# A layer of cross attention and mixture-of-experts on one core: down products three items behind, longer register reads, and stores moved behind later loads

## The chip, the core and the metric

The kernel runs on one core of a Trainium2 chip. The metric is the time of the whole program on the device, in microseconds (us). Five engines work side by side and are tied by semaphores: TensorE (PE in the profile, its weight loads PEld, its sequencer's own work PEldq), VectorE (DVE), ScalarE (ACT), GpSimd (POOL) and SyncE (SP), which here only issues DMAs.

## The reference

```python
x = x + xattn(layernorm(x), ctx, ctx, mask, ...)      # 32 x 128 tokens of 128, 16 heads of 8
x = x + ffn(layernorm(x), ...)

def ffn(h):
    rw = route(h)                  # 64 experts, top 8 of the 4 best of 8 groups, weights scaled by 2.5
    expert_out = vmap(lambda g, u, d: (silu(h @ g.T) * (h @ u.T)) @ d.T)(Wg, Wu, Wd)   # inner size 88
    routed = einsum('eth,te->th', expert_out, rw)
    shared = (silu(h @ Sg.T) * (h @ Su.T)) @ Sd.T                                      # inner size 176
    return routed + shared
```

All is float32; products are made on TensorE from float16 pairs (high and low half), three matmuls for one product.

## The kernel before

The 4096 tokens are eight chunks of 512. Attention takes the first 395 us or so and is not touched, except that its last chunk but one also makes the tables for the sparse half. The feed-forward part treats the chunks in two ways. Chunks 4 to 7 are **dense**: all 64 experts are worked out for every token, as 44 blocks of 128 hidden rows and 2 for the shared expert, weighted by the expanded routing weights. Chunks 0 to 3 are **sparse**: each token's row is scattered (by GpSimd, indirect DMA) to slots of its 8 experts, 128 tiles of 256 slots, each tile of one expert. A **group** is two tiles, 512 slots.

A list `ORDER` of 256 items n sets the order on every engine: 8 shared items, 60 dense ones, then 64 groups with a dense item behind every eighth group (`MIXED` of them, 7), then the dense rest. `N_LAST` is the item behind the last group. For each item the engines do the following.

- TensorE, `front(n)`: gate and up products into banks n % 2 and 2 + n % 2 of PSUM; six 128x512 matmuls for a dense item (lines 1671 to 1673), twelve 128x256 for a group (1736 to 1738). Then `back(n - 2)`: the down product of two items before; three matmuls (again 1671 to 1673, reading `q_st` and `k_st`), or twelve small ones for a group (1755 to 1757).
- ScalarE: `silu(n)` (899), `high(n - 1)`, the float16 high half of the hidden rows (905), the copy of even groups' down products (915).
- VectorE: silu times up (1219, or 1226 where there is no routing weight), the low half of n - 1 (1231), times the routing weight (`hidden`, 1241), the copy of odd groups' down products (1252). The float32 hidden rows `h_f`, and their halves `h_hi` and `h_lo`, have two turns each, n % 2.
- GpSimd: from `N_LAST` on the low half of the odd dense items (674), and the gathers (685): 128 indirect DMAs that fetch each token's eight result rows, spread over the items up to NI - 14, the first one behind the stores of all groups. ScalarE weighs the rows (922), VectorE adds them (1312, 1317).
- SyncE: `load_group` (478), a transposing DMA that brings a group's rows into one of four buffers, once the up product four groups before is done; `store_group` (485), which stores a copied down product. Its program for them is one queue:

```python
for g in range(NGR):
    if g + XB < NGR:
        load_group(g + XB)
    store_group(g)
```

Which expert a tile belongs to is known only on the device. TensorE reads the column offsets of its tiles' experts into registers, for `READ` = 8 groups at a time, from two rows of `off_i` (times 88 for gate and up, times 128 for down), in `read_offsets` (1804). In front of group 0, 8, 16 and so on it is one item ahead.

Of the kernel before, what the change touches and what calls it, by code (L numbers as in the profile page):

```python
# [59 lines left out]
MIXED = 7  # L60
# [11 lines left out]
READ = 8  # L72
# [17 lines left out]
def build(nc, x, ctx_in, mask, wq, wk, wv, wo, bq, bk, bv, bo, gate_w, gate_b,  # L90
          w_all, consts, sel, onehot, lists, tables, ranks, out):
    ctx = ExitStack()
    with ctx:
# [56 lines left out]
        steps = lists_s[0:NE, 256 + 3 * NE:256 + 3 * NE + 2]  # L150
# [3 lines left out]
        off_f = tables_s[0:2, 0:NT]  # L154
# [4 lines left out]
        off_i = sb("off_i", [2, NT], I32)  # L159
# [59 lines left out]
        h_hi, h_lo = (st.rearrange("p k j t -> p k (j t)") for st in (q_st[:, :, :, :], k_st[:, :, :, :]))  # L219
# [106 lines left out]
        def row_weighing(n):  # L326
            return spread(n, N_LAST + 10, NI - 2, ST * TK)
# [72 lines left out]
        def _(sp):  # L400
# [112 lines left out]
        def _(pool):  # L513
# [157 lines left out]
            def low(n):  # L671
                low_waits(pool, n)
                at = rows_of(n), n % 2
                g.tensor_tensor(h_lo[at[0], at[1], :], h_f[at[0], at[1], :], h_hi[at[0], at[1], :],  # L674
# [14 lines left out]
            for n in range(NI):  # L689
# [8 lines left out]
                for e in spread(n, N_LAST + 1, NI - 14, ST * TK):  # L698
                    gather(e // TK, e % TK)
# [3 lines left out]
        def _(act):  # L703
# [125 lines left out]
            def chunk(c, prev, nxt):  # L829

                for u in range(NU):
                    copy_rows(c, u)
                    if isinstance(c, int) and c == NC - 2:
# [8 lines left out]
                        if u == 6:  # L842
                            copy_sums("offsets", off_f, slice(0, 2), slice(0, NT), s_of, 1)
# [57 lines left out]
            def high(n):  # L901
                rows, k = rows_of(n), n % 2
                act.wait_ge(s_h, n + 1)
                wait(act, s_d, n - 1)
                a.activation(h_hi[rows, k, :], h_f[rows, k, :], ACT.Copy).then_inc(s_hh, 1)  # L905
# [18 lines left out]
            for n in range(NI + 2):  # L924
# [16 lines left out]
                if n >= 2:  # L941
                    m2, j2 = dense_at(n - 2)
                    if j2 == RB - 1:
                        y_copy(m2, n - 2)
                    if grouped(n - 2) and nth(n - 2, "group") % 2 == 0:
                        slot_rows(nth(n - 2, "group"))
# [5 lines left out]
        def _(dve):  # L952
# [275 lines left out]
            def low(n):  # L1228
                low_waits(dve, n)
                k = n % 2  # L1230
                v.tensor_tensor(h_lo[:, k, :], h_f[:, k, :], h_hi[:, k, :], ALU.subtract).then_inc(s_hlv, 1)  # L1231
# [88 lines left out]
            for n in range(NI):  # L1320
                for e in row_weighing(n):
                    if e % TK == TK - 1:
                        for part in range(4):
                            combining.setdefault(min(n + 1 + part, NI + 1), []).append((e // TK, part))

            for n in range(NI + 2):
# [33 lines left out]
                if grouped(n - 2) and nth(n - 2, "group") % 2:  # L1360
                    slot_rows(nth(n - 2, "group"))
# [6 lines left out]
                if nth(n - 2, "shared") is not None and nth(n - 2, "shared") % RS == RS - 1:  # L1368
                    add_shared(nth(n - 2, "shared") // RS)
                if n >= 7 and dense_at(n - 7)[1] == RB - 1:  # L1370
                    output(dense_at(n - 7)[0])
# [6 lines left out]
        def _(pe):  # L1378
# [149 lines left out]
            def find_offsets(done, place=MAIN):  # L1528
                wait(pe, s_c2, 1)
                wait(pe, place[1], done)  # L1530
                t.matmul(place[0][0:2, 0:NT], steps, passed[:, :], start=True, stop=True).then_inc(s_of, 1)
# [178 lines left out]
            def down(n, block, start=False, stop=False):  # L1710
                wait_low(pe, n)
                split_product(bank(6), bass.ds(2 * WC + down_place(block) * 128, 128), h_hi[:, n % 2, :], h_lo[:, n % 2, :],
# [28 lines left out]
            def group_down(n, firsts):  # L1741
# [8 lines left out]
                for q in range(CB):  # L1750
                    out_ = slot_bank(g % 2)[:, q * 128:(q + 1) * 128]
                    first = q // HS * SL + q % HS
                    h, l = (st[0:EI, k, first:first + HS * 127 + 1:HS] for st in (h_hi, h_lo))
# [6 lines left out]
            def shared_down(n):  # L1760
# [5 lines left out]
                for b in range(CB):  # L1766
                    out_ = bank(4 + c % 2)[:, b * 128:(b + 1) * 128]
                    h, l = (st[:, n % 2, b * 128:(b + 1) * 128] for st in (h_hi, h_lo))
# [5 lines left out]
            def front(n):  # L1774
# [10 lines left out]
            def back(n):  # L1785
# [13 lines left out]
            def read_offsets(first):  # L1799
# [104 lines left out]
```

## Time and profile before

| | us |
|---|---|
| three runs | 954.99, 964.87, 965.48 (median 964.87) |
| the profiled execution | 963.94 |
| its span, first to last instruction | 962.1 |
| TensorE busy, mean granted clock | 837.1 (87%), 0.963 |
| VectorE, ScalarE, GpSimd busy | 728.7, 548.5, 506.7 |

Stages are told by their time from the span's start. The groups run from 506 to 691.4 us. A gap is idle time of an engine just before an instruction, with what ended it ("<-"); "issue" means that the engine's own sequencer was late. A busy matmul row includes some 0.17 us in which the next one already overlaps.

### The profile page before, as it was taken

To read this page: it belongs to the slowest core of one execution; us is meant where nothing else is said; L and a number is where in the kernel's file an instruction comes from. 1 tells how busy PE (TensorE), PEld (TensorE's weight loads), DVE (VectorE), ACT (ScalarE), POOL (GpSimd) and SP (SyncE) were. 2 spreads that over 40 slices of the span, in tenths; PEclk is the share of its full clock that TensorE was granted. 3 is DMA by queue.
4 is the path that set the end of the run, shared out by engine and by line. 5 is a ranking of instruction groups with operands and counts; after the bars stand their busy time and mean duration, and the time that the engine had idled before them with its cause. 6 is when DMAs were issued, how large, how long until landed. Compare 5 with 4: busy or idle time off the path is not lost.

```text
span 962.1 us, 23367 instructions
## 1 busy us (share of the span) xinstructions
PE 837.1 (87%) x8125; PEld 532.0 (55%) x8125; DVE 728.7 (76%) x1497; ACT 548.5 (57%) x1022; POOL 506.7 (53%) x609
## 2 busy tenths in 40 slices
PE   4988888898887987799998888888789989899896
PEld 2555555555564654345456787788644444454453
DVE  1456687867768678999987787676578888889886
ACT  3655545555554446455665455565456766666664
POOL 6245637556563666777770000000078888888862
PEclk9999999979989899999999999999999999999998
DMA  5044627263521227111118888888411121111100
GB/s 155 13 133 136 177 60 203 55 171 109 145 56 61 97 67 128 49 49 48 50 61 161 179 178 176 176 201 190 137 42 40 36 58 40 37 48 50 47 25 22
DMA packets 160854, 93.01 MB, mean 97 GB/s; under 512 B 86454, under 2 KB 155254, under 8 KB 160502
## 3 DMA queue, kind: packets, MB, share of 16 engines
q1 hardware_dynamic: 152566, 74.95, 31.6%
q0 software_dynamic: 8192, 16.79, 6.1%
q8 instruction: 59, 0.97, 0.4%
q14 instruction: 37, 0.30, 0.1%
HBM read 28.01 MB, written 46.92 MB: 78 GB/s over the span
## 4 chain that ended last, share of the span: by engine, by line
PE 33%; DVE 6%; POOL 5%; DMA 5%; issue 5%; ACT 2%; SPq 1%; POOLq 0%; DVEq 0%; ACTq 0%
PE ps L1671 8%; PE ps L1673 7%; PE ps L1672 7%; DMA xrow<-slot_rows_in 5%; POOL k_st L674 3%; PE ps L1736 2%; POOL stage L685 2%; PE ps L1737 2%; PE ps L1738 2%; DVE w_in L1241 2%; ACT q_st L905 2%; DVE k_st L1231 2%; DVE v_z L1219 1%; PE ps L1755 1%; PE ps L1757 1%
## 5 line engine op out<-in xcount | busy, mean ns | idle before, releaser
L899 ACT ACTIVATE v_z<-ps 128x512 f32<-128x512 f32 (+1 forms) x256 | 152.6, 596 | 189.9 <-PE ps L1673 121.2
L674 POOL TENSOR_TENSOR k_st<-w_in,q_st 128x512 f16<-128x512 f32 x59 | 68.9, 1167 | 218.2 <-ACT q_st L905 204.3
L905 ACT ACTIVATE q_st<-w_in 128x512 f16<-128x512 f32 (+1 forms) x256 | 159.8, 624 | 38.9 <-DVE w_in L1241 37.0
L618 POOL DMA_INDIRECT slot_rows_in<-xrow,idx x128 | 132.5, 1035 | 38.2 <-issue 38.2
L1219 DVE TENSOR_TENSOR v_z<-v_z,ps 128x512 f32<-128x512 f32 x176 | 120.1, 682 | 36.9 <-PE ps L1673 34.9
L685 POOL DMA_INDIRECT stage<-slot_rows_out,idx x128 | 129.6, 1012 | 34.4 <-issue 28.6
L1671 PE MATMUL ps<-x2t_hi,w_hi 128*128 128x512 f16 x384 | 145.9, 380 | 1.8 <-issue 1.8
L1672 PE MATMUL ps<-x2t_lo,w_hi 128*128 128x512 f16 x384 | 145.8, 380 | 0.0
L1673 PE MATMUL ps<-x2t_hi,w_lo 128*128 128x512 f16 x384 | 145.7, 379 | 0.0
L1231 DVE TENSOR_TENSOR k_st<-w_in,q_st 128x512 f16<-128x512 f32 x197 | 135.1, 686 | 7.5 <-issue 6.4
L995 DVE TENSOR_REDUCE negmax<-ps 128x8 bf16<-128x1024 f32 x64 | 78.3, 1223 | 65.3 <-PE ps L1443 60.0
L1241 DVE TENSOR_TENSOR w_in<-v_z,ps 128x512 f32<-128x512 f32 x176 | 119.9, 681 | 1.9
L1226 DVE TENSOR_TENSOR w_in<-v_z,ps 88x512 f32<-88x512 f32 (+1 forms) x80 | 54.6, 682 | 59.1 <-PE ps L1738 47.6
L1671 PE MATMUL ps<-q_st,w_hi 128*128 128x512 f16 x184 | 71.0, 386 | 32.2 <-POOL k_st L674 21.9
L1736 PE MATMUL ps<-xrow,w_hi 128*88 128x256 f16 x256 | 73.2, 286 | 27.3 <-DMA xrow<-slot_rows_in 14.7
L786 ACT ACTIVATE p_s<-ps 128x1024 f32<-128x1024 f32 x64 | 65.5, 1024 | 14.5 <-PE ps L1476 12.5
L1737 PE MATMUL ps<-xrow,w_hi 128*88 128x256 f16 x256 | 72.5, 283 | 0.0
L1738 PE MATMUL ps<-xrow,w_lo 128*88 128x256 f16 x256 | 72.4, 283 | 0.0
L1671 PEld LDWEIGHTS ps<-x2t_hi,w_hi 128*128 128x128 f16 x384 | 51.2, 133 | 38.2 <-issue 2.8
L1672 PE MATMUL ps<-k_st,w_hi 128*128 128x512 f16 x184 | 70.0, 380 | 0.0
L1673 PE MATMUL ps<-q_st,w_lo 128*128 128x512 f16 x184 | 70.0, 380 | 0.0
L1673 PEld LDWEIGHTS ps<-x2t_hi,w_lo 128*128 128x128 f16 x384 | 51.0, 133 | 32.0 <-issue 0.3
(204 smaller groups left out, 1757.3 us busy)
## 6 DMA issues: line engine op xcount, KB each, us to landing
slot_rows_in<-zeros SPq DMA_DIRECT2D x16, 1024.0 KB, 9.0
w_in<-w_all_dram SPq DMA_DIRECT2D x48, 184.0 KB, 3.4
slot_rows_out<-x2tf SPq DMA_DIRECT2D x16, 256.0 KB, 2.7
slot_rows_out<-xn SPq DMA_DIRECT2D x16, 256.0 KB, 2.6
slot_rows_out<-o_t SPq DMA_DIRECT2D x16, 256.0 KB, 2.8
slot_rows_out<-v_st SPq DMA_DIRECT2D x16, 256.0 KB, 3.6
stage<-x_dram SPq DMA_DIRECT2D x8, 256.0 KB, 3.8
stage<-ctx_dram SPq DMA_DIRECT2D x8, 256.0 KB, 2.8
```

What stands on the lines that cost most here:

```text
L618: g.indirect_dma_start(xs[:, :], bass.IndirectOffsetOnAxis(ap=idx[:, done:done + 1], axis=0), xrow[:, i, :], None).then_inc(s_scat[done % ...
L674: g.tensor_tensor(h_lo[at[0], at[1], :], h_f[at[0], at[1], :], h_hi[at[0], at[1], :], ALU.subtract).then_inc(s_hl, 1)
L685: g.indirect_dma_start(gbuf[:, i % XB, k, :], None, ys[:, :], bass.IndirectOffsetOnAxis(ap=idx[:, done:done + 1], axis=0)).then_inc(s_gat[ ...
L899: a.activation(sg[rows, k, :], bank(k)[rows, :], ACT.Silu).then_inc(s_sg, 1)
L905: a.activation(h_hi[rows, k, :], h_f[rows, k, :], ACT.Copy).then_inc(s_hh, 1)
L1219: v.tensor_tensor(gu[:, k, :], sg[:, k, :], bank(2 + k), ALU.mult).then_inc(s_gup, 1)
L1231: v.tensor_tensor(h_lo[:, k, :], h_f[:, k, :], h_hi[:, k, :], ALU.subtract).then_inc(s_hlv, 1)
L1241: v.tensor_tensor(h_f[:, k, :], gu[:, k, :], bank(4 + r // SB % 2), ALU.mult).then_inc(s_h, 1)
L1671: t.matmul(out, w_hi[:, w_at], a, start=start, stop=False)
L1672: t.matmul(out, w_hi[:, w_at], b, start=False, stop=False)
L1673: return t.matmul(out, w_lo[:, w_at], a, start=False, stop=stop)
L1736: t.matmul(out_, expert(w_hi, base, firsts[i]), a, start=True, stop=False)
```

## The change

Four things are done together. (1) `back` runs three items behind `front` (`LAG` = 3), and everything that follows a down product moves with it; the high and low halves get four turns (`TURNS` = 4), the two new ones in `sel_s`, which attention no longer needs. The float32 rows stay at two turns. (2) One table row of expert numbers is read in place of two rows of offsets, for 16 groups at a time, and the multiplications by 88 and 128 are made where the number is used. (3) SyncE stores group g - 2 behind the load of group g + 4. (4) Six dense items stand among the groups, not seven; row weighing and gathers begin and end an item or so elsewhere.

```diff
-MIXED = 7
+MIXED = 6
-READ = 8
+READ = 16
+STORE_LAG = 2
+LAG = 3
+TURNS = 4
...
-        h_hi, h_lo = (st.rearrange("p k j t -> p k (j t)") for st in (q_st[:, :, :, :], k_st[:, :, :, :]))
+        h_hi, h_lo = ([st[:, k].rearrange("p j t -> p (j t)") for st in pair for k in range(TURNS // 2)]
+                      for pair in ((q_st, sel_s[:, 0:2]), (k_st, sel_s[:, 2:4])))
...
-            return spread(n, N_LAST + 10, NI - 2, ST * TK)
+            return spread(n, N_LAST + 12, NI - 2, ST * TK)
...
-            wait(eng, s_d, n - 1)
+            wait(eng, s_d, n - TURNS + 1)
...
-            for g in range(NGR):
+            for g in range(NGR + STORE_LAG):
                 if g + XB < NGR:
                     load_group(g + XB)
-                store_group(g)
+                if g >= STORE_LAG:
+                    store_group(g - STORE_LAG)
...
-                for e in spread(n, N_LAST + 1, NI - 14, ST * TK):
+                for e in spread(n, N_LAST + LAG, NI - 13, ST * TK):
                     gather(e // TK, e % TK)
...
-            for n in range(NI + 2):
+            for n in range(NI + LAG):
...
-                    group_gate_and_up(n, [offsets[g * TG + i, 0] for i in range(TG)])
+                    group_gate_and_up(n, [offsets[g * TG + i] * EI for i in range(TG)])
...
-                    group_down(n, [offsets[g * TG + i, 1] for i in range(TG)])
+                    group_down(n, [offsets[g * TG + i] * D for i in range(TG)])
...
-                for k, size in enumerate((EI, D)):
-                    _, values = nc.values_load_multi_w_load_instructions(
-                        off_i[k:k + 1, first:first + READ * TG], engines=[mybir.EngineType.PE],
-                        min_val=0, max_val=size * (NE - 1),
...
-                    for i in range(READ * TG):
-                        offsets[first + i, k] = values[i]
+                _, values = nc.values_load_multi_w_load_instructions(
+                    off_i[0:1, first:first + READ * TG], engines=[mybir.EngineType.PE], min_val=0, max_val=NE - 1,
...
+                for i in range(READ * TG):
+                    offsets[first + i] = values[i]
...
-                if n >= 2:
-                    back(n - 2)
+                if n >= LAG:
+                    back(n - LAG)
```

## Rows read from the trace of the kernel before

**Rows 1.** Stages: length; busy PE, PEld, DVE, ACT, POOL; clock, DMA share, GB/s.

```profile
395.00:420.00 25.00, 19.43 (x86) 9.84 (x85) 23.69 (x58) 11.65 (x19) 19.51 (x19) 1.00 0.15 48
420.00:505.00 85.00, 84.94 (x385) 43.74 (x383) 77.64 (x124) 51.66 (x86) 65.33 (x63) 1.00 0.17 53
506.00:691.40 185.40, 156.48 (x1591) 142.36 (x1592) 129.19 (x247) 99.68 (x176) 0.00 (x0) 0.95 0.82 179
...
700.30:928.50 228.20, 207.84 (x935) 109.69 (x933) 196.30 (x309) 151.35 (x321) 189.10 (x179) 1.00 0.16 43
928.50:962.10 33.60, 26.10 (x112) 12.89 (x109) 24.30 (x40) 18.10 (x38) 8.19 (x8) 0.90 0.06 18
```

**Rows 2.** Waits, 506 to 691.4 us: waiter, releaser, us in total, times, longest.

```profile
PE ps L1736 <- DMA xrow<-slot_rows_in: 14.7, 11, 2.4
PE ps L1736 <- issue: 12.4, 6, 2.4
```

**Rows 3.** The register loads (line 1804): duration ns min, median, max.

```profile
L1804 PEldq TENSOR_LOAD <-off_i x16: 1101/1107/1426, 505.0 to 663.0; - x16
```

**Rows 4.** TensorE in order of time, two of its gaps.

```profile
507.63 0.40 PE L1671 MATMUL ps<-x2t_hi,w_hi 128*128 128x512 f16 x1 [1.81 <-issue]
...
574.61 0.30 PE L1736 MATMUL ps<-xrow,w_hi 128*88 128x256 f16 x1 [2.02 <-DMA xrow<-slot_rows_in]
```

**Rows 5.** A window at half clock, the first of six.

```profile
528.70:532.00 3.30, 3.30 (x24) 3.10 (x23) 2.12 (x4) 1.06 (x2) 0.00 (x0) 0.50 0.32 69
```

**Rows 6.** SyncE in order of time around two loads, and the matmul that waits for group 11.

```profile
534.23 0.36 SPq L485 DMA_DIRECT2D slot_rows_out<-o_t  x1
534.63 1.28 SPq L478 DMA_TRANSPOSE xrow<-slot_rows_in  x1
...
539.54 0.30 PE L1736 MATMUL ps<-xrow,w_hi 128*88 128x256 f16 x1 [1.69 <-DMA xrow<-slot_rows_in]
...
564.80 1.37 SPq L478 DMA_TRANSPOSE xrow<-slot_rows_in  x1
...
570.72 2.66 SPq L478 DMA_TRANSPOSE xrow<-slot_rows_in  x1
...
574.05 1.28 SPq L478 DMA_TRANSPOSE xrow<-slot_rows_in  x1
```

**Rows 7.** Waits, 700 to 929 us.

```profile
POOL stage L685 <- issue: 28.6, 111, 0.3
PE ps L1671 <- POOL k_st L674: 19.5, 29, 1.0
POOL k_st L674 <- issue: 7.0, 15, 0.7
```

**Rows 8.** GpSimd in order of time, 844 to 851 us.

```profile
844.16 1.16 POOL L674 TENSOR_TENSOR k_st<-w_in,q_st 128x512 f16<-128x512 f32 x1 [0.44 <-issue]
...
847.99 0.94 POOL L685 DMA_INDIRECT stage<-slot_rows_out,idx  x1 [0.30 <-issue]
848.94 1.18 POOL L674 TENSOR_TENSOR k_st<-w_in,q_st 128x512 f16<-128x512 f32 x1
850.28 1.40 POOL L685 DMA_INDIRECT stage<-slot_rows_out,idx  x1 [0.16 <-issue]
```

**Rows 9.** TensorE's sequencer, address operations of gate and up: ns min, median, max.

```profile
L1736 PEldq FUSED_REGOPS  x256: 37/46/51, 509.3 to 688.9; - x128
...
L1755 PEldq FUSED_REGOPS  x128: 37/42/42, 514.4 to 695.0; - x128
```

**Rows 10.** DMA: a window of the group stage; group loads, median us to landing.

```profile
560.00:580.00 20.00, 17.58 (x191) 16.27 (x192) 17.05 (x37) 11.93 (x22) 0.00 (x0) 1.00 0.94 193
...
xrow<-slot_rows_in SPq DMA_TRANSPOSE x64, 3.3
```

**Rows 11.** Waits, 395 to 420 us.

```profile
PE ps L1671 <- DVE k_st L1231: 5.6, 4, 2.1
```

**Rows 12.** The first gather.

```profile
700.37 0.99 POOL L685 DMA_INDIRECT stage<-slot_rows_out,idx  x1 [3.09 <-PE ps L1673]
```

More of the change, by code:

```diff
@@ L842, in chunk @@
                         if u == 6:
-                            copy_sums("offsets", off_f, slice(0, 2), slice(0, NT), s_of, 1)
+                            copy_sums("offsets", off_f, slice(0, 1), slice(0, NT), s_of, 1)
                     if u == 0:
@@ L903, in high @@
                 act.wait_ge(s_h, n + 1)
-                wait(act, s_d, n - 1)
-                a.activation(h_hi[rows, k, :], h_f[rows, k, :], ACT.Copy).then_inc(s_hh, 1)
+                wait(act, s_d, n - TURNS + 1)
+                a.activation(h_hi[n % TURNS][rows, :], h_f[rows, k, :], ACT.Copy).then_inc(s_hh, 1)
             def y_copy(m, n):
@@ L1323, in _ @@
                         for part in range(4):
-                            combining.setdefault(min(n + 1 + part, NI + 1), []).append((e // TK, part))
-            for n in range(NI + 2):
+                            combining.setdefault(min(n + 1 + part, NI + LAG - 1), []).append((e // TK, part))
+            for n in range(NI + LAG):
                 m, j = dense_at(n)
@@ L1359, in _ @@
                     weigh_experts(NC - 1)
-                if grouped(n - 2) and nth(n - 2, "group") % 2:
-                    slot_rows(nth(n - 2, "group"))
+                if grouped(n - LAG) and nth(n - LAG, "group") % 2:
+                    slot_rows(nth(n - LAG, "group"))
                 if grouped(n):
@@ L1367, in _ @@
                         join_weights(step - SC * ROW_STEPS)
[L1368 to L1371, printed above, removed]
+                if nth(n - LAG, "shared") is not None and nth(n - LAG, "shared") % RS == RS - 1:
+                    add_shared(nth(n - LAG, "shared") // RS)
+                if n >= LAG + 5 and dense_at(n - LAG - 5)[1] == RB - 1:
+                    output(dense_at(n - LAG - 5)[0])
                 for i, part in combining.get(n, ()):
@@ L1530, in find_offsets @@
                 wait(pe, place[1], done)
-                t.matmul(place[0][0:2, 0:NT], steps, passed[:, :], start=True, stop=True).then_inc(s_of, 1)
+                t.matmul(place[0][0:1, 0:NT], steps, passed[:, :], start=True, stop=True).then_inc(s_of, 1)
             def find_places(h, done, place=MAIN):
@@ L1752, in group_down @@
                     first = q // HS * SL + q % HS
-                    h, l = (st[0:EI, k, first:first + HS * 127 + 1:HS] for st in (h_hi, h_lo))
+                    h, l = (st[n % TURNS][0:EI, first:first + HS * 127 + 1:HS] for st in (h_hi, h_lo))
                     cols = bass.ds(firsts[q * 128 // SL], D)
@@ L1802, in read_offsets @@
                     pe.wait_ge(s_act, 1)
-                for k, size in enumerate((EI, D)):
-                    _, values = nc.values_load_multi_w_load_instructions(
-                        off_i[k:k + 1, first:first + READ * TG], engines=[mybir.EngineType.PE],
-                        min_val=0, max_val=size * (NE - 1),
-                        skip_runtime_bounds_check_because="sums of the constant steps end at the last expert's columns")
-                    for i in range(READ * TG):
-                        offsets[first + i, k] = values[i]
-            for n in range(NI + 2):
+                _, values = nc.values_load_multi_w_load_instructions(
+                    off_i[0:1, first:first + READ * TG], engines=[mybir.EngineType.PE], min_val=0, max_val=NE - 1,
+                    skip_runtime_bounds_check_because="the count of experts that end at or ahead of a tile, the last left out")
+                for i in range(READ * TG):
+                    offsets[first + i] = values[i]
+            for n in range(NI + LAG):
                 m, j = dense_at(n)
```

32 lines of the change are left out of this document (16 added, 16 removed).

## The prediction

> **What bounds the kernel now.** I read the stages first, as busy time in windows [rows 1]. Up to 505 us this change touches little: from 420 to 505 us TensorE is busy 84.9 of 85 us. The two stages that matter lose time in different ways. In the group stage (506 to 691.4 us, 185.4 us) TensorE is busy 156.5 us and idle 28.9 us, and its mean granted clock is 0.95. In the last stage (691.4 to 962.1 us, 270.7 us) it is idle only in small pieces, 20.4 us of them in the 228.2 us in which GpSimd gathers.
>
> Next, who ended the idle time of the group stage [rows 2]. Two releasers carry it. "Issue", 12.4 us in 6 gaps, is TensorE's own sequencer: before groups 8, 16, ... it reads registers by two loads of 1.1 us each [rows 3], and nothing is issued meanwhile. A seventh such read hides under a DMA label (the 2.02 us gap at 574.61 us), and an eighth, the first, is the 1.81 us ahead of 507.6 us. Eight reads thus cost 12.4 + 1.8 + 2.0 = 16.2 us, 2.0 us each [rows 2, 4]. The transposing loads of slot rows are the other: 14.7 us less that 2.0 is 12.7 us in 10 gaps, the longest 2.4 us [rows 2, 4]. The third loss is the clock: six stretches of 3.4 us at 0.50 (1.2 GHz), five of them right after a register read, one after the 2.4 us gap; the first of them stands in [rows 5]. At half speed such a stretch loses 1.7 us, together 10.2 us.
>
> Why the loads are late is in SyncE's queue [rows 6]. Group 11's load is issued at 534.63 us, right behind the store of group 6 (534.23 us; the stores run behind the loads), and TensorE waits for it until 539.54 us. Load g+5 stands behind store g, and that waits for a down product two items after g's gate and up.
>
> In the gathering stretch the releaser is the low half by GpSimd, 19.5 of TensorE's 20.4 us [rows 7]. But GpSimd itself is nearly full: it waits only 7.0 us there for a high half, and between its gathers there is a 0.30 us pause that each has, whoever waits [rows 7, 8]. So there are two different causes: latency in the group stage, GpSimd's throughput in the last.
>
> **The change part by part.** (1) Register reads. Four reads in place of eight, each of 32 values in one row instead of 16 in each of two. The trace has no read of 32. Bounds: 1.1 us if the load's time doesn't grow with its length, 2.2 us if it does or is split [rows 3]. I take 2.0 us of idle time each, as now, since the nearest row is the same 32 values in two loads. 4 x 2.0 = 8.0, against 16.2: **-8.1 us** (-11.7 at the short end). The Trainium skill (Runtime: NRT & Kernel Launch, Instruction fetch mechanics) says that a register load takes about 200 ns a register. By it a read of 32 is an estimated 6.4 us; the rows have 16 registers in 1.10 us, 69 ns each, so the measurement speaks against it.
>
> The offsets are now multiplied by 88 and by 128 on TensorE's sequencer. Today it works out four addresses a group for gate and up, at 37 to 51 ns, and two more for down [rows 9]. The product may fold into these (0) or add six operations: 6 x 46 ns x 64 = 17.7 us, if none were hidden. They lie beside matmuls (a group's 12 at 128x256 and 12 small ones take 2 us), so I take 0 and keep up to 5 us for the range.
>
> (2) Clock. Of the seven reads in mid-stage five were followed by half clock. Three are left in mid-stage, so about two of those, plus one behind a late load as now: three stretches gone, 3 x 1.7 = **-5 us** (-1.7 to -10).
>
> (3) Loads of slot rows. Load g+5 now stands behind store g-2, whose down product comes three items after its front, that is one item after g's. It was two. Each load is issued one item, 2.0 us, earlier, and a gap averages 1.3 us. By latency alone 12.7 us falls to about 0.5. But the DMA engines have to carry it. They are busy 0.82 of 185.4 us, 152 us in all, or 2.38 us a group [rows 1]; the highest share in 20 us is 0.94 [rows 10]. 152 / 0.94 = 162 us is then the shortest stage that this traffic has shown itself able to go through. SyncE's own queue says the same: in its unbroken stretch four loads and four stores take from 564.80 to 574.05 us, 2.31 us a group, since every fourth load's issue takes 2.7 instead of 1.3 us [rows 6]. Items (1) to (3) and the dense item that leaves would give 185.4 - 8.1 - 5 - 12.2 - 1.9 = 158.2; the DMA bound is later, so the stage is 162: **-23.4 us** in all.
>
> The stores' own waits: SyncE at store g-2 waits less than it did. The copies of the down products (ScalarE and VectorE) move with their product to one item later; queued behind them are the next SiLU and the next gate-times-up, and the down product they wait for is issued ahead of both, as now. The operands' four turns take away waits of the high and low halves for a down product that has long been done; nothing in the rows waited there, 0.
>
> (4) Lag of three. In 395 to 420 us TensorE waits 5.6 us for the low half by VectorE [rows 11]. VectorE is busy 23.7 of 25 us there, so only one item's worth can be lent: **-2 us** (0 to -4).
>
> (5) The gathering stretch. It is now 102 items and 128 gathers, and stays that. GpSimd: 189.1 us busy, about 30 us pauses that the gathers carry, 7.7 us idle ahead of low halves. A low half may now come one item later for TensorE, though not for VectorE: the float32 operand still has two turns, so the hidden product of n+2 waits for the low half of n. That still covers the present pattern, where three gathers between two low halves make TensorE wait (848.94 us: the low half starts as the gather ends) and two make GpSimd wait 0.44 us [rows 8]. GpSimd then runs without a break: 7.7 + 0.8 = -8.5 us. So TensorE's 20.4 us don't all come back.
>
> (6) What surrounds it. The first gather waits for the last group's store to land and starts at 700.37 us, 9.0 us after the groups' fronts end [rows 12]. Three dense fronts now lie ahead of that product instead of two: +2.0, and no half clock there: -0.5. After the last gather (928.5 us) 33.6 us are left; TensorE can be one item further by then (-2.0) and has 1.3 us of small gaps that the lag covers: -3.3. The extra dense item is inside these terms, since GpSimd and not TensorE counts the 102 items. Last stage: +1.5 - 8.5 - 3.3 = **-10.3 us** (-3 to -14).
>
> Sum: -23.4 - 2 - 10.3 = -35.7 us. The profiled execution took 963.9 us (span 962.1), 0.9 us under the median of 964.9 of the runs shown: 963.9 - 35.7 = **928 us**.
>
> **The rivals.** *DMA takes back what the reads give.* The reads are also pauses in which loads catch up. If the 12.7 us of load waits stay, the group stage gains only the clock, part of the reads and the moved item, about 8 us: 963.9 - 8 - 2 - 10.3 = 943.6. For it: DMA at 0.94 where groups follow one another without a read. Against: the median load lands 3.3 us after its issue [rows 10], and even group 11's, needed 4.9 us after its issue, waited 1.69 us for being issued late; two more microseconds cover both.
>
> *The last stage is TensorE's.* If GpSimd's gathers compress (some take 1.40 us, others 0.95 [rows 8]), the 20.4 us come back, and about 5 elsewhere: -25 instead of -10.3, 913 us. Against: the count of gathers and pauses above.
>
> *The last stage gives nothing,* because the two turns of the float32 operand hand GpSimd's delay to VectorE, whose queue is busy 196.3 of 228.2 us [rows 1]. Then the added front costs its 2 us: 963.9 - 23.4 - 2 + 2 = 940.5.
>
> *Slower: the sequencer becomes the bound.* If the multiplication were worked out anew for each of a group's 24 matmuls, 24 x 46 ns = 1.1 us a group, 70.7 us over 64 groups [rows 9]. The rows don't show how far the sequencer runs ahead; I take 0.3 us a group, 20 us, as hidden, an estimate from there being no gaps inside a group now: 928 + 50 = 978. It decides from about 12 such operations exposed a group (35 us). Against: today's six addresses serve 24 matmuls, so addresses are shared.
>
> *A read of 32 costs far more than two of 16.* At three times the present pair, 4 x 4.2 = 17 us more: 945. Nothing in the rows supports growth faster than the number of registers. The rule of the Trainium skill named above would be of this kind.
>
> **How the numbers follow.** Forecast (918 to 938) 0.50; DMA takes back 0.20; last stage nothing 0.11; TensorE's last stage 0.09; read of 32 0.03; slower by the sequencer 0.04; no change at all, by a wait that I don't see, 0.03. A range of 911 to 947 takes in the forecast, the two cases at 940 and 944, the one at 913 and the ends of the bounds, and leaves out some 0.15. Within 1% (9.6 us, about what these runs can tell: the three spread from 955.0 to 965.5) is 954 to 974: 0.05 with the tails of the neighbours. Slower by over 1%: 0.04. Faster by over 1%: 0.91.
>
> **What would show it.** In the changed profile: four reads, their loads' durations (1.1 or 2.2 us); "issue" ahead of the first gate matmul near 8 us; waits for slot rows below 6 us with a DMA share over 0.90 in the group stage; two or three half-clock stretches; a group stage of about 162 us; in the gathering stretch GpSimd without idle time ahead of its low halves, 220 us from first to last gather, and TensorE still waiting for GpSimd, some 12 us. I am wrong if the DMA share rises to 0.95 while load waits stay above 10 us, if the stretch of the gathers falls under 212 us or stays at 228, or if sequencer operations a group grow from six to many and small gaps appear between matmuls of a group.

## The result and the profile after

Before and after, timed by turns on one chip: 965.17 us (median of 4 runs, 954.99 to 968.58) and **916.16 us** (median of 4 runs, 911.25 to 923.83). The ratio is 0.9516 with a 95% interval of 0.9417 to 0.9615. The forecast was 928 us, its band 918 to 938, its range 911 to 947. So the median is 12 us faster than the forecast, just below the band and inside the range. The ratios here and below are of fast runs alone: three of the seven runs of the kernel before that belong to e1 to e4 were in a slower state and are left out of them, though not of the median of 956.8. The profiled execution of the changed kernel is the fastest of its four and took 911.25 us with a span of 909.4 us and a mean granted clock of 0.981, against 963.94, 962.1 and 0.963.

The four stages of the changed kernel, by TensorE's own starts. The columns are stretch, length, busy time with instructions for PE, PEld, DVE, ACT and POOL, granted clock, DMA share, GB/s. The first line is the feed-forward part before the first register read, the second the group stage, the third the step to the first gather, the fourth the gathering stretch.

```profile
346.50:494.20 147.70, 136.80 (x699) 74.62 (x696) 134.16 (x263) 80.57 (x142) 108.12 (x105) 0.99 0.33 67
496.00:644.60 148.60, 142.81 (x1575) 132.61 (x1574) 126.10 (x245) 98.15 (x173) 0.00 (x0) 1.00 1.05 219
644.60:656.20 11.60, 11.60 (x83) 7.54 (x82) 10.17 (x18) 7.85 (x14) 2.32 (x2) 1.00 0.34 115
656.20:878.20 222.00, 208.93 (x937) 109.24 (x936) 208.62 (x307) 146.77 (x320) 185.41 (x177) 1.00 0.17 44
```

The second line stands for the first of [rows 1]. The group stage went from 185.4 to 148.6 us, where I had 162. TensorE's idle time in it fell from 28.9 to 148.60 - 142.81 = 5.8 us. Its busy time fell from 156.5 to 142.8 us: 10.2 us are the clock (now 1.00 over the stage: no stretch at 0.50 is left), about 2 us are the dense item that moved out, and 1.5 us I can't place. The DMA share rose to 1.05.

Who ended the idle time of that stage, and of the gathering stretch (waiting line, releaser: us in total, times, longest). These answer to [rows 2] and [rows 7].

```profile
PE ps L1741 <- DMA xrow<-slot_rows_in: 2.6, 3, 1.5
PE ps L1741 <- DVE w_in L1231: 2.1, 4, 0.7
PE ps L1741 <- issue: 0.7, 1, 0.7
PE ps L1676 <- issue: 0.4, 1, 0.4
```

```profile
POOL stage L690 <- issue: 27.9, 107, 1.3
POOL sel_s L679 <- issue: 3.6, 9, 0.5
...
PE ps L1676 <- POOL k_st L679: 10.5, 21, 1.5
PE ps L1676 <- DVE v_z L1224: 1.4, 5, 0.4
PE ps L1676 <- ACT v_z L904: 0.5, 1, 0.5
```

In the first fence the 14.7 us of slot rows are down to 2.6 us, and the 12.4 us of "issue" to 0.7 us (the 0.4 us answer to the 1.81 us of [rows 4]); two of the four reads now end under VectorE's label, which is told below. In the second, TensorE waits 10.5 instead of 19.5 us for GpSimd's low half, and GpSimd's own wait for a high half is 3.6 instead of 7.0 us. The pause ahead of the gathers (27.9 us) is as it was.

The register loads and the address operations on TensorE's sequencer, in ns (least, median, most), which answer to [rows 3] and [rows 9]:

```profile
L1808 PEldq TENSOR_LOAD <-off_i x4: 2416/2522/2577, 494.2 to 603.9; - x4
...
L1741 PEldq FUSED_REGOPS  x256: 46/46/51, 499.2 to 643.0; - x128
```

A load of 32 registers lasts 2.52 us, somewhat more than two of 1.10. The address operations are 256 for gate and up, as many as before, at 46 ns: the multiplications by 88 and 128 added none.

The end of GpSimd's wait and the first gather, which answer to [rows 12]:

```profile
654.90 1.17 POOL L679 TENSOR_TENSOR k_st<-w_in,q_st 128x512 f16<-128x512 f32 x1 [2.55 <-DVE w_in L1246]
656.21 0.99 POOL L690 DMA_INDIRECT stage<-slot_rows_out,idx  x1
```

It starts 11.6 us after the groups' fronts end, 9.0 before, and now a low half that waits for VectorE stands ahead of it.

**The ledger.** I cut each profiled execution at the same landmarks: the first matmul of the feed-forward part, of the first group, of the first dense front behind the groups, then the start of the first and of the last gather, and the end. All numbers below are us from such traces; medians and ratios are of the timed runs, each against runs of the kernel before on its own chip (whose medians were 965.2, 956.8, 959.4 and 963.4).

| kernel | attention | shared, dense | groups | to gather | gathers | rest | feed-forward | median | ratio (95%) |
|---|---|---|---|---|---|---|---|---|---|
| before | 354.7 | 154.9 | 181.7 | 9.1 | 227.2 | 34.6 | 607.4 | 965.2 | 1 |
| after | 346.5 | 152.8 | 145.2 | 11.7 | 222.0 | 31.2 | 562.9 | 916.2 | 0.952 (0.942 to 0.962) |
| e1 lag two | 352.4 | 156.3 | 149.6 | 9.1 | 228.2 | 34.1 | 577.2 | 930.1 | 0.976 (0.966 to 0.986) |
| e2 stores one group behind | 343.2 | 153.0 | 171.3 | 11.7 | 222.5 | 32.3 | 590.9 | 937.4 | 0.986 (0.975 to 0.998) |
| e3 old reads | 350.4 | 152.8 | 150.9 | 12.8 | 222.6 | 31.6 | 570.6 | 923.5 | 0.968 (0.959 to 0.978) |
| e4 seven mixed items | 354.8 | 152.6 | 144.7 | 11.0 | 223.1 | 31.7 | 563.0 | 917.5 | 0.961 (0.951 to 0.972) |
| e5 half the gathers | 353.6 | 152.6 | 144.6 | 11.7 | 197.1 | 35.3 | 541.4 | 896.8 | one run |
| e6 third turn of h_f | 348.8 | 152.3 | 144.5 | 11.7 | 223.5 | 31.5 | 563.5 | 915.8 | 0.957 (0.953 to 0.960) |
| e7 before + store order | 353.3 | 154.9 | 167.4 | 8.5 | 227.1 | 34.0 | 591.9 | 943.5 | 0.983 (0.979 to 0.986) |
| e12 before + reads | 357.8 | 156.4 | 166.4 | 8.5 | 227.2 | 34.1 | 592.5 | 944.0 | 0.984 (0.977 to 0.991) |
| e9 a third to GpSimd | 349.4 | 152.6 | 145.6 | 11.5 | 204.7 | 30.9 | 545.3 | 897.1 | 0.934 (0.929 to 0.939) |
| e10 e9, seven mixed | 352.1 | 152.7 | 148.7 | 12.4 | 203.7 | 31.3 | 548.8 | 899.7 | 0.935 (0.929 to 0.942) |
| e11 a quarter to GpSimd | 349.6 | 152.9 | 145.1 | 10.7 | 207.5 | 33.4 | 549.7 | 904.7 | 0.941 (0.935 to 0.947) |

The attention stage warns against reading totals. Its code is the same in all of them but for the second row of the offset table, yet it takes from 343 to 358 us. The two lines below are that stage of the kernel before and of the one after, same columns as the first fence: the same 4729 matmuls, a mean granted clock of 0.94 and of 0.96.

```profile
0.00:354.70 354.70, 298.75 (x4729) 188.29 (x4729) 235.00 (x626) 187.26 (x335) 199.37 (x318) 0.94 0.38 109
```

```profile
0.00:346.50 346.50, 291.96 (x4729) 183.84 (x4729) 232.15 (x626) 187.26 (x335) 199.59 (x318) 0.96 0.38 112
```

So 8.2 of the 52.7 us between the two spans are not the change's. The feed-forward part, 607.4 to 562.9, is 44.5 us shorter. Against the forecast's -35.7 that is 8.8 us more, and the steps are judged on this number: -2.1 ahead of the groups (-2 forecast), -36.5 in them (-23.4), -6.0 behind (-10.3). Each row of the ledger is one execution; the part ahead of the groups differs by up to 1.5 us between kernels with the same lag.

### The profile page after: what moved, and what is told of

The parts are those of the page before. It is cut to its first block and busy times, and to the rows that moved or that the text cites. A ratio compares the mean times of both kernels' runs of the same rounds, so it can differ in the third digit from the quotient of the medians.

```text
span 909.4 us, 23353 instructions
## 1 busy us (share of the span) xinstructions
PE 817.5 (90%) x8125; PEld 520.7 (57%) x8125; DVE 737.5 (81%) x1497; ACT 538.9 (59%) x1022; POOL 504.6 (55%) x609
## 3 DMA queue, kind: packets, MB, share of 16 engines
q1 hardware_dynamic: 152566, 74.95, 34.6%
## 5 line engine op out<-in xcount | busy, mean ns | idle before, releaser
L904 ACT ACTIVATE v_z<-ps 128x512 f32<-128x512 f32 (+1 forms) x256 | 149.9, 586 | 69.3 <-PE ps L1743 41.1
L679 POOL TENSOR_TENSOR sel_s<-w_in,sel_s 128x512 f16<-128x512 f32 x30 | 35.1, 1169 | 169.0 <-ACT sel_s L910 162.0
L910 ACT ACTIVATE sel_s<-w_in 128x512 f16<-128x512 f32 (+1 forms) x128 | 80.2, 626 | 69.7 <-DVE w_in L1246 66.8
L910 ACT ACTIVATE q_st<-w_in 128x512 f16<-128x512 f32 (+1 forms) x128 | 80.1, 626 | 58.0 <-DVE w_in L1246 55.8
L1236 DVE TENSOR_TENSOR sel_s<-w_in,sel_s 128x512 f16<-128x512 f32 x98 | 75.7, 772 | 3.6 <-issue 3.4
L1741 PE MATMUL ps<-xrow,w_hi 128*88 128x256 f16 x256 | 70.1, 274 | 5.4 <-DMA xrow<-slot_rows_in 2.6
L791 ACT ACTIVATE p_s<-ps 128x1024 f32<-128x1024 f32 x64 | 65.5, 1024 | 13.9 <-PE ps L1481 11.9
L1236 DVE TENSOR_TENSOR k_st<-w_in,q_st 128x512 f16<-128x512 f32 x99 | 69.4, 701 | 4.0 <-issue 3.5
L1743 PE MATMUL ps<-xrow,w_lo 128*88 128x256 f16 x256 | 69.7, 272 | 0.0
L1742 PE MATMUL ps<-xrow,w_hi 128*88 128x256 f16 x256 | 69.7, 272 | 0.0
L1677 PEld LDWEIGHTS ps<-x2t_lo,w_hi 128*128 128x128 f16 x384 | 52.3, 136 | 23.2 <-issue 0.3
```

Of the source, the lines that this page charges most:

```text
L904: a.activation(sg[rows, k, :], bank(k)[rows, :], ACT.Silu).then_inc(s_sg, 1)
L910: a.activation(h_hi[n % TURNS][rows, :], h_f[rows, k, :], ACT.Copy).then_inc(s_hh, 1)
L1236: v.tensor_tensor(h_lo[n % TURNS], h_f[:, k, :], h_hi[n % TURNS], ALU.subtract).then_inc(s_hlv, 1)
L1677: t.matmul(out, w_hi[:, w_at], b, start=False, stop=False)
L1741: t.matmul(out_, expert(w_hi, base, firsts[i]), a, start=True, stop=False)
```

## The experiments

### Which edit gives what: each undone, each alone

**e1**, the lag of the down products undone and all else kept:

```
-LAG = 3
+LAG = 2
```

> The changed kernel with the down product two items behind again (LAG = 2), all else as changed. Theory A (the third item of lag gives TensorE's sequencer a lead that covers a register read): each of the four reads shows again as a gap of 2 us or more ahead of a group's first matmul, 8 us in all where the changed kernel has 2.4, with half clock behind two or three of them; the gathering stretch goes back from 222 to about 228 us; together 16 to 22 us slower than the changed kernel, about 935 us. Theory B (a single read is cheaper by itself, and the lag is worth little): gaps of 0.4 to 0.7 us stay, the group stage keeps its 148 us, and the time rises by 5 us at most.

Measured 930.1 us; the feed-forward part is 577.2 us, 14.3 us more than with the third item, where 16 to 22 were expected: 4.4 in the groups, 3.5 ahead of them, 6.4 in the last stage (271.3 against 264.9 us). The waits of TensorE in the group stage:

```profile
PE ps L1741 <- issue: 6.5, 3, 2.4
...
PE ps L1741 <- DMA xrow<-slot_rows_in: 1.2, 1, 1.2
```

The slot rows no longer make it wait, with or without the third item; the reads do. This kernel's second read starts at 542.37 us and lasts 2.14 us; all four:

```profile
L1808 PEldq TENSOR_LOAD <-off_i x4: 2142/2460/2652, 502.8 to 620.5; - x4
...
542.62 0.22 PE L1762 MATMUL ps<-p_s,sel_s 88*128 x1
544.78 0.30 PE L1741 MATMUL ps<-xrow,w_hi 128*88 128x256 f16 x1 [1.94 <-issue]
```

TensorE's last matmul ends at 542.84 us, so it has only 0.47 us of work left when the load starts, and then stands for 1.94 us. In the changed kernel the same read starts at 530.99 us and lasts 2.53 us, and TensorE goes on until 533.10:

```profile
532.71 0.38 PE L1678 MATMUL ps<-q_st,w_lo 128*128 128x512 f16 x1
533.79 0.30 PE L1741 MATMUL ps<-xrow,w_hi 128*88 128x256 f16 x1 [0.69 <-DVE w_in L1231]
```

The gap is 0.69 us, and the label names another engine, as the matmul's last wait was VectorE's. The changed kernel's other three reads show 0.36, 0.69 and 0.61 us. So the lag of three hides most of a read: with it, TensorE's sequencer has 2.11 us of work issued ahead when it comes to the load, with two 0.47 us. Both gaps are the load's time less that lead, plus 0.27 us (2.14 - 0.47 + 0.27 and 2.53 - 2.11 + 0.27).

**e2**, the store moved by one group instead of two, all else kept. With a lag of three this gives a load the distance that it had before the change: load g+5 stands behind store g-1, whose down product comes two items after g's front.

```
-STORE_LAG = 2
+STORE_LAG = 1
```

> The changed kernel with the store one group behind the load in place of two (STORE_LAG = 1). With a lag of three this puts load g+5 behind a down product two items after g's front, the distance it had before the change. Theory A (the distance of the store decides over the loads' waits): waits for slot rows rise from 2.6 us to 10 us or more, with a half-clock stretch or two, 10 to 18 us slower, about 930 us. Theory B (the lag of three gives the loads their time): waits stay under 5 us, the time within 3 us of the changed kernel's 916.

Measured 937.4 us, with a group stage of 171.3 us, 26.1 longer:

```profile
PE ps L1741 <- DMA xrow<-slot_rows_in: 24.6, 21, 2.6
```

This is 21 us slower than the changed kernel, more than the 10 to 18 expected. The waits for slot rows are back, and larger than the 12.7 us before the change, at the same distance. What differs is the rest of the idle time: the reads, 16.2 us of pauses before, are nearly hidden here, and TensorE's idle time in the stage is 26.8 us against 29.0, so at this distance the load waits take over most of what the reads leave. This fits the first rival, with late issue and not a full DMA as the cause: the share over this stage is 0.89, and from group 8 on a load is issued 4.6 us on average ahead of the matmul that needs it, 5.1 before and 5.4 in the changed kernel. A lag of three without any move of the stores would put them one item later still; no run has it. With a lag of two the two-group move alone removes the waits (e7 below).

**e3**, the eight pairs of reads of 16 instead of four reads of 32:

```
-READ = 16
+READ = 8
...
-off_i = sb("off_i", [1, NT], I32)
+off_i = sb("off_i", [2, NT], I32)
...
-                    group_gate_and_up(n, [offsets[g * TG + i] * EI for i in range(TG)])
+                    group_gate_and_up(n, [offsets[g * TG + i, 0] for i in range(TG)])
```

> The changed kernel with the reads of before: eight of them, each of two loads of 16 values, offsets already multiplied. Theory A (the lead covers all but some 0.6 us of a read): four more gaps of 0.3 to 0.7 us, no half clock, 2 to 4 us slower than the changed kernel. Theory B (the single read is what made them cheap): eight gaps near 2 us, half clock behind some, 12 to 20 us slower.

Measured 923.5 us, feed-forward 570.6 us, 7.7 more than the changed kernel, of which 5.7 in the groups:

```profile
PE ps L1741 <- DVE w_in L1231: 4.3, 5, 1.1
PE ps L1741 <- issue: 3.0, 2, 2.2
PE ps L1741 <- DMA xrow<-slot_rows_in: 1.6, 3, 0.9
```

Expected were 2 to 4 us. Seven of the eight pairs stand in the gaps with the first two labels, 7.3 us, and the first in one of 0.5 us ahead of them: a pair costs 1.0 us on average where it cost 2.0, with one gap of 2.2 us and one stretch at half clock behind it. Fewer reads and a longer lag hide the same loss, so the two gains don't add: the reads are worth 7.7 us here and 14.9 us on the kernel before (e12).

**e7** and **e12** are the kernel before with one edit each: the stores two groups behind (e7), or a read of 32 with the multiplications on the sequencer (e12).

```
-            for g in range(NGR):
+            for g in range(NGR + 2):
                 if g + XB < NGR:
                     load_group(g + XB)
-                store_group(g)
+                if g >= 2:
+                    store_group(g - 2)
```

> The kernel before with one part of the change alone: SyncE stores group g-2 behind the load of g+4. Theory A (late loads are a matter of the queue's order): waits for slot rows fall from 14.7 us to the one that hides a register read, 2 to 4 us, the eight reads stay at about 2 us each with half clock behind most, and the group stage is 11 to 15 us shorter. Theory B (the DMA engines are the limit, and the order only moves the wait): less than 6 us shorter.

```
-READ = 8
+READ = 16
...
-        off_i = sb("off_i", [2, NT], I32)
+        off_i = sb("off_i", [1, NT], I32)
...
-                    group_gate_and_up(n, [offsets[g * TG + i, 0] for i in range(TG)])
+                    group_gate_and_up(n, [offsets[g * TG + i] * EI for i in range(TG)])
```

> The kernel before with the register reads of the change alone: four loads of 32 expert numbers, multiplied where used. Theory A (a load's time grows with its registers, 2.5 us for 32, and with a lag of two nothing covers it; reads also let late loads of slot rows catch up): four gaps of about 2 us, 8 us instead of 16, three half-clock stretches fewer, but the waits for slot rows grow by some of that; the group stage is 5 to 12 us shorter, no gap inside a group from the multiplication. Theory B (a read is cheap once it is one load): gaps under 1 us each, and 14 us shorter or more.

The waits of the group stage, first e7 and then e12:

```profile
PE ps L1737 <- issue: 17.0, 7, 2.9
```

```profile
PE ps L1736 <- DMA xrow<-slot_rows_in: 17.0, 14, 2.8
...
PE ps L1736 <- issue: 3.7, 2, 2.0
```

In e7 no wait for slot rows is left, the reads' gaps are rather larger than before (17.0 us in seven, where the same seven took 14.4), and the groups are 14.3 us shorter, as expected. In e12 there are half as many reads, at 1.7 to 2.0 us each, and the groups are 15.3 us shorter, more than the 5 to 12 expected: five of the six half-clock stretches are gone, at 1.7 us each. Of its 17.0 us, 1.95 us are a read's gap under the DMA label (at 593.43 us), so the waits for slot rows grew from 12.7 to 15.0 us. The growth fits the reasoning of the first rival, that reads are pauses in which loads catch up, but at 2.3 us of price and not as a floor. With e1 the parts add up: the store order gives 15.5 us of feed-forward alone (607.4 to 591.9), the reads 14.9 us alone (to 592.5), both with a lag of two 30.2 us (to 577.2), and the third item 14.3 us on top. How many half-clock stretches each of these executions had (five in e7, one in e12 and in e1, none after) is part of these numbers.

**e4**, seven mixed dense items instead of six:

```
-MIXED = 6
+MIXED = 7
```

> The changed kernel with seven dense items among the groups in place of six. Theory A (GpSimd's 128 gathers, not the count of dense items, set the length of the gathering stretch): the group stage grows by 1.9 us less the waits for late loads near group 52 that it removes (about 1 us), and the last stage gives nothing back: 0 to 2 us slower. Theory B (TensorE or VectorE sets the last stage, by the item): the last stage shortens by 2.0 to 2.2 us, so the time falls by 0 to 2 us.

Nothing: feed-forward 563.0 against 562.9 us. The groups are no longer for one dense item more (144.7 against 145.2 us), though the item costs about 2 us, since the waits there fall by as much, from 5.8 to 3.5 us. Two of the three late loads of the changed kernel lie after its last mixed item, at 617.53 and 627.42 us; the third, 0.44 us, is ahead of the first group.

### What holds the last stage

**e5** leaves out half of the gathers (those of every second slot of a token), which halves GpSimd's main work:

```
+                if k % 2 == 0:
-                g.indirect_dma_start(gbuf[:, i % XB, k, :], None, ys[:, :],
+                    g.indirect_dma_start(gbuf[:, i % XB, k, :], None, ys[:, :],
...
-                    act.wait_ge(s_gat[i % XB], 16 * TK * (i // XB + 1))
+                    act.wait_ge(s_gat[i % XB], 8 * TK * (i // XB + 1))
```

> The changed kernel with 64 of the 128 gathers left out (the odd ones of each token's eight; the rows that they would bring are not fetched, so the sparse tokens' sums are not the reference's). Theory A (GpSimd's gathers and low halves set the gathering stretch): TensorE stops waiting for GpSimd's low halves there and the stretch from first to last gather falls from 222 to 200 to 208 us. Theory B (VectorE sets it, busy 209 of 222.8 us): it stays above 216 us, and TensorE's waits turn to VectorE.

The gathering stretch, same columns as the first fence:

```profile
662.50:859.60 197.10, 197.10 (x919) 111.81 (x918) 182.73 (x302) 150.51 (x317) 120.49 (x113) 1.00 0.10 29
```

The stretch is shorter than the 200 to 208 us expected. TensorE is busy all of 197.1 us, while GpSimd still makes its 50 low halves. So it is GpSimd's time that makes the stretch 222 us long. TensorE needs 197.1 us for the 919 matmuls here, by which the 937 of the changed kernel's stretch would take an estimated 201 us.

**e6** gives the float32 operand h_f a third turn, so that VectorE's product may run an item further ahead of GpSimd:

```
-        h_f = w_in[:, :, :].rearrange("p k c -> p (k c)")[:, 0:2 * CT].rearrange("p (k t) -> p k t", k=2)
+        h_two = w_in[:, :, :].rearrange("p k c -> p (k c)")[:, 0:2 * CT].rearrange("p (k t) -> p k t", k=2)
+        h_f = [h_two[:, 0, :], h_two[:, 1, :], v_flat[:, 4 * CT:5 * CT]]
...
...
-                wait_low(dve, n - 2)
+                wait_low(dve, n - 3)
```

> The changed kernel with three turns of the float32 hidden rows instead of two. Theory A (GpSimd is full, the turns matter little): the last stage is 0 to 3 us shorter, since GpSimd's own waits there are only 3.6 us. Theory B (the two turns hand GpSimd's delay to VectorE and cost the rest of what the lag should bring): 5 to 10 us shorter.

```profile
657.30:880.80 223.50, 209.17 (x940) 109.82 (x938) 213.50 (x310) 147.85 (x323) 187.30 (x178) 1.00 0.15 44
```

```profile
PE ps L1677 <- POOL k_st L680: 12.0, 22, 1.5
```

223.5 against 222.0 us, and the same wait of TensorE for GpSimd. The two turns of h_f are not what holds the stage; that rival falls.

**e9** gives GpSimd a third of the low halves instead of half of them:

```
-            return n >= N_LAST and m is not None and j % 2 == 1
+            return n >= N_LAST and m is not None and j % 3 == 1
```

> The changed kernel with every third dense item's low half on GpSimd in the last stage instead of every second; the other 19 or so go to VectorE at 0.68 us. Theory A (GpSimd is the bound of the gathering stretch, at about 1 us a low half): the stretch falls from 222 to 209 to 214 us, and VectorE is full. Theory B (VectorE is as near its limit, and takes 0.6 us more for each): the stretch stays within 3 us or gets longer.

```profile
659.00:863.70 204.70, 203.95 (x941) 112.98 (x940) 196.04 (x326) 149.06 (x322) 163.71 (x161) 1.00 0.17 48
```

**897.1 us, ratio 0.9341 (0.9289 to 0.9392): faster than both kernels.** TensorE is busy 203.95 of 204.7 us. The stretch came out below the 209 to 214 us expected of it, and one reason can be read on VectorE. Its low halves in the kernel before, in e1 (lag of two, four turns), in the changed kernel and in e9, each over the gathering stretch (count, busy us, mean ns), and below them the changed kernel's product with the routing weight, which has one operand in PSUM:

```profile
L1231 DVE TENSOR_TENSOR k_st<-w_in,q_st 128x512 f16<-128x512 f32 x51 | 35.0, 686 | 0.0
```

```profile
L1236 DVE TENSOR_TENSOR sel_s<-w_in,sel_s 128x512 f16<-128x512 f32 x26 | 17.7, 683 | 0.0
```

```profile
L1236 DVE TENSOR_TENSOR sel_s<-w_in,sel_s 128x512 f16<-128x512 f32 x26 | 26.3, 1013 | 0.2
L1236 DVE TENSOR_TENSOR k_st<-w_in,q_st 128x512 f16<-128x512 f32 x25 | 18.6, 746 | 0.1
```

```profile
L1236 DVE TENSOR_TENSOR k_st<-w_in,q_st 128x512 f16<-128x512 f32 x35 | 24.3, 693 | 0.6 <-issue 0.6
L1236 DVE TENSOR_TENSOR sel_s<-w_in,sel_s 128x512 f16<-128x512 f32 x34 | 23.4, 687 | 1.2 <-issue 0.9
```

```profile
L1246 DVE TENSOR_TENSOR w_in<-v_z,ps 128x512 f32<-128x512 f32 x98 | 66.8, 682 | 3.1 <-POOL k_st L679 1.4
```

The four turns alone change nothing (683 ns in e1). It is the lag of three that puts VectorE's low halves beside GpSimd's: 18 of the 51 in the changed kernel lie beside one and take 1242 ns on average, the other 33 take 686. The products with an operand in PSUM lie beside one 50 times and take 685 ns there. In e9 VectorE makes 18 low halves more, and yet its busy time falls from 208.6 to 196.0 us, for the row additions, which also read two operands from SBUF, fall from 45.2 to 31.4 us. One pair of the changed kernel:

```profile
786.64 1.16 POOL L679 TENSOR_TENSOR k_st<-w_in,q_st 128x512 f16<-128x512 f32 x1
...
787.04 1.32 DVE L1236 TENSOR_TENSOR sel_s<-w_in,sel_s 128x512 f16<-128x512 f32 x1
```

VectorE's instruction starts 0.40 us into GpSimd's, and ends 0.56 us after it. The Trainium skill (SBUF — State Buffer, Who interferes with whom) says that a VectorE instruction with two SBUF inputs contends with a GpSimd one that reads SBUF, and that the ports they share are an exclusive lock. Held for GpSimd's whole instruction, the lock would make this one an estimated 0.76 + 0.69 = 1.45 us long, and 1.32 us were measured, so the trace roughly agrees.

**e11** goes on to a quarter, **e10** adds the seventh mixed item to e9:

```
-            return n >= N_LAST and m is not None and j % 3 == 1
+            return n >= N_LAST and m is not None and j % 4 == 1
```

> The changed kernel with every fourth dense low half on GpSimd. VectorE then has about 8 more low halves in the gathering stretch than with every third, 5 us on top of 196 busy of 204.7 us. If VectorE becomes the bound, the stretch grows from 204.7 to 206 to 210 us with TensorE waiting for VectorE; if TensorE stays the bound, it is 203 to 205 us.

```profile
658.40:865.90 207.50, 205.65 (x941) 112.02 (x940) 199.69 (x333) 149.29 (x321) 157.88 (x154) 1.00 0.18 47
```

```
-MIXED = 6
+MIXED = 7
```

> Every third dense low half on GpSimd, and seven dense items among the groups instead of six. If the last stage is now counted by TensorE's items (it idles only 1.2 us in the gathering stretch), one item fewer there is worth 2 us, and the group stage takes the item in its load waits at 0 to 1 us as it did before: 1 to 2 us less than the 897 us of the kernel with six. If GpSimd still sets the stretch, no difference or 1 us more.

```profile
666.00:869.60 203.60, 201.68 (x924) 110.10 (x923) 195.06 (x319) 146.48 (x318) 164.01 (x160) 1.00 0.18 48
```

A quarter gives 904.7 us against 897.1 for a third, but on different chips, and the intervals of the ratios overlap. In the profiles its feed-forward part is 4.4 us longer: 2.8 in the stretch, where VectorE is now busy 199.69 of 207.5 us, and 2.5 behind the last gather. So a quarter gives no more than a third. That VectorE sets the stretch then is not shown, as TensorE waits only 1.2 us for it there. e10, from which 1 to 2 us were expected, brought nothing measurable: 899.7 us, ratio 0.9354 (0.929 to 0.9418). In its profile the group stage has one wait of 2.42 us for slot rows and one stretch at half clock behind it, at 645 us. Whether those two belong to the seventh item or to chance stays open.

## Where the prediction was right and where it was wrong

The kernel got 49 us faster where I had 37; of the trace, the feed-forward part -44.5 where the sum said -35.7. The causes named were the right ones, but three sizes were off, and they partly cancel: 13.1 us more than forecast in the groups, 4.3 us less behind them. That the total fell into the range is in part luck. Step by step:

- **Register reads, near in the load, wrong in its exposure.** A read of 32 takes 2.52 us, above the upper bound of 2.2, though in e12 three of four took 2.15 us; why it is longer here stays open. The step that failed was "2.0 us of idle time each, as now". The four reads cost 0.36 + 0.69 + 0.69 + 0.61 = 2.4 us, not 8.0 (and 16.2 less 8.0 is 8.2, not 8.1). The prediction took the gap from the row of a kernel with a lag of two and left it unchanged while item (4) lengthened the lag. e1 is that kernel, and there a gap of 1.94 us stands. The multiplications cost 0, as put: 256 address operations of 46 ns. These loads, from a table in SBUF, are 79 ns a register. The rule of the Trainium skill (Runtime: NRT & Kernel Launch, Instruction fetch mechanics), about 200 ns a register for what it calls uncached loads, doesn't agree with them.
- **Clock, too small.** -5 against about -10.2: the step that failed is "about two of those, plus one behind a late load as now". All six stretches went. They stood behind gaps of 1.8 to 2.4 us, and no gap in the group stage is longer than 1.45 us now. e1, with gaps up to 2.4 us, kept one stretch, e3 and e12 one each, e2 two, e7 five.
- **Loads of slot rows: latency right, the floor wrong.** "The DMA bound is later, so the stage is 162" is another step that failed. Without it the sum stood at 158.2; less 5.6 for the reads and 5.2 for the clock, and with 2.9 us of late loads and their like (the 2.6 above and 0.83 in two more gaps, for 0.5), that is 150.3, and the stage took 148.6. I took 0.94, called the highest share in 20 us, as what DMA can reach. The reading was wrong in the trace of the kernel before already, where 0.94 is the window from 560 us, and the one that starts 5 us later has 1.12:

```profile
565.00:585.00 20.00, 16.83 (x184) 15.45 (x183) 16.62 (x37) 11.48 (x21) 0.00 (x0) 1.00 1.12 209
```

  The changed kernel's share is 1.05 over 148.6 us, and in single windows of 20 us:

```profile
540.00:560.00 20.00, 20.00 (x230) 19.05 (x227) 19.58 (x43) 14.19 (x25) 0.00 (x0) 1.00 1.11 240
580.00:600.00 20.00, 20.00 (x227) 18.55 (x224) 16.03 (x27) 14.21 (x26) 0.00 (x0) 1.00 1.16 247
...
620.00:640.00 20.00, 17.71 (x205) 16.90 (x204) 13.69 (x22) 11.85 (x22) 0.00 (x0) 1.00 1.18 234
```

  In the first two TensorE is busy all 20 us with that share. So 0.94 was no ceiling. The median load lands 3.6 us after its issue, 3.3 before. SyncE's pace of 2.31 us a group, which I gave as a second witness, was none either: the 64 groups with six dense items take 145.2 us, 2.27 us a group all in, or (145.2 - 12) / 64 = 2.08 us without the dense items. SyncE's loads and stores take 117.5 of the 144.7 us from the first to the last matmul of the groups, so its queue is not full either. Something of a limit may be there at the very end: after the last mixed item two loads came late, 0.70 and 1.45 us, with a share of 1.18.
- **Lag at the start, right in size.** -2 against 154.9 to 152.8 in the ledger, -2.1 us, and TensorE's idle time there fell by 2.2 us (13.9 to 11.7). But it is a net of two things, of which the prediction had one. The waits of down products for a low half, 11.9 us, are gone; 7.8 us are left in waits for VectorE's products (lines 1224 and 1231), of which from 395 to 420 us:

```profile
PE ps L1676 <- DVE v_z L1224: 4.3, 3, 2.1
```

  And a wait of 2.8 us for VectorE is new, at 372.24 us, ahead of the matmul that expands the routing weights (line 1709), with 3.4 us at a clock of 0.50 behind it. All kernels here with a lag of three have this wait (2.6 to 2.8 us), none with a lag of two.
- **The gathering stretch, right in cause, too large.** GpSimd bounds it (e5, e9) and TensorE still waits for it, 10.5 us where I had "some 12". But "GpSimd then runs without a break" failed: its wait for high halves went from 7.0 to 3.6 us, not to 0, and the stretch from 227.2 to 222.0, -5.2 instead of -8.5. Only 3.4 of the 5.2 us are this wait; one low half fewer falls into the stretch (50 for 51, of 1.17 us each), and the rest is the gathers' own time. The start of the low halves is set by VectorE's product, and VectorE got slower beside GpSimd, 1013 and 746 ns for 686. That the lag of three makes it slower is shown by e1 beside the changed kernel; that this is what keeps the last 3.6 us is argued and was not isolated by a run.
- **The surroundings, near.** The step to the first gather grew by 2.6 us (+1.5 predicted), the rest after the last gather went down by 3.4 (-3.3). The last stage in all is -6.0 where I had -10.3.

Of the rivals, "DMA takes back what the reads give" is refuted for this kernel by the share of 1.05 beside 2.6 us of load waits; e12 shows the effect that it rests on, and e2 shows that without the second group of the store's move 24.6 us of load waits would have stood. "The last stage gives nothing" is refuted by its 6.0 us and by e6. "The last stage is TensorE's" didn't come about by this change (TensorE is idle 13.1 of 222.0 us), but is what e9 makes of it. The sequencer didn't become the bound, and a read of 32 takes 2.52 us, not three times the pair.

## What to carry to other kernels

A gap that a sequencer's register load leaves is about the load's time less the work already issued ahead of it, so a change that lets an engine run further ahead also shrinks such gaps; price the two edits together. A busy share of the DMA engines that a slower kernel shows is what it asked for and not what they can do: it makes no floor unless transfers that were issued in time are seen to land late, and the highest share is looked for in windows at every start, not in those of one grid alone. Where an engine is bound by throughput (GpSimd with gathers here), deeper buffering moves little, and moving its divisible work to the neighbour with slack gives more: 17.6 us of the feed-forward part here by one constant. A quarter gave no more than a third.

## What the runs showed beyond that

Loading 16 registers took 1.10 to 1.61 us and 32 took 2.14 to 2.80 us in the kernels here, so the time goes roughly with the number. The profile's DMA share, which sums the time of packets, passes 1.0 (1.18 in 20 us). VectorE's low halves, with two operands in SBUF, take 1242 ns for 686 beside those of GpSimd, and its products with one in PSUM take 685 for 679. And the attention stage, the same code in every kernel of this page, differed by up to 15 us between profiled executions (343.2 to 357.8), with a mean clock of 0.94 in one and 0.96 in another.
